# Eleven wide bf16 products added to TensorE's stream at three places of the cross attention

## The chip, the cores and the metric

One Trainium2 chip, all eight NeuronCores, each with an eighth of a batch of 64 sequences (8 sequences of 128 tokens, width 128). The metric is the device time of one launch in microseconds, that of the slowest core. In this text TensorE is PE, VectorE is DVE, ScalarE is ACT and GpSimd is POOL, as the profile calls them.

## The reference, cut to what matters

The program is a two-layer decoder. Layer 0 is causal attention, a cross attention with an MLP, and a mixture of experts; layer 1 is two selective-scan (Mamba) blocks with a memory read, a cross attention to `ctx_1024`, and a second mixture of experts. Each is followed by a layer norm. The change lies in layer 1's cross attention:

```python
def _L1_xattn_ref(q, k, v, Wq, bq, Wk, bk, Wv, bv, Wo, bo):
    query = _split_heads(q @ Wq + bq)          # 16 heads of 8
    key_ = _split_heads(k @ Wk + bk)           # 77 keys from ctx_1024
    value = _split_heads(v @ Wv + bv)
    logits = jnp.einsum('bhqd,bhkd->bhqk', query, key_) / jnp.sqrt(jnp.asarray(DEPTH, query.dtype))
    attn = jax.nn.softmax(logits, axis=-1)
    out = jnp.einsum('bhqk,bhkd->bhqd', attn, value)
    ...
    return concat @ Wo + bo
...
x = _layernorm(x + _L1_attn_ref(x, ...), axis=-1)
x = _layernorm(x + _L1_xattn_ref(x, ctx_1024, ctx_1024, ...), axis=-1)
x = _layernorm(x + _L1_ffn_ref(x, ...), axis=-1)
```

## The kernel before

Each core works on two groups (g = 0, 1) of four sequences. The phases are written by hand, engine by engine, with semaphores; the order on an engine is the order of the code, and no scheduler changes it. Neighbouring phases overlap: a phase is a generator whose steps are interleaved with the tail of the phase before and the beginning of the one after.

`cross_attention` (tiles named `xa_...`) runs in steps t. A unit n is four heads of one sequence; there are 16 units in a group, 32 in all. Step t on PE does, in this order: `turn(t - 1)`, four transposes of the probabilities into the PSUM bank `xa_pT` (L931); on even t `score_pair(t + 2)`, sixteen small products into the score banks (L918); `weigh_values` for unit t - 5, with the value products at L948 and the sums at L952; a projection if `at_step` has one for this t; and on t = 10, 14, ... `project_out` (L961, L962). `project(("x", 1, 0))` belongs to step 7: it transposes the second group's input `x` into the bank `xa_side` (L888) and waits for `normed_x`, the last layer norm of the scan phase, which DVE writes at L2751 (`r_x`). Steps 8 to 11 hold the four query projections of the second group (L890), also into `xa_side`, which ACT reads at L1012 and L1014 into `xa_full` and `xa_high` before the next may be written. `tail(t)` is what the scan phase (`ss_...`) still has to do after step t; its last product on PE, L2381, stands in step 5.

On the other engines: DVE takes the maxima of the scores (L1068) and copies three of four transposed tiles to `xa_probsT` (L1075); ACT does the exponentials (L1023) and the fourth copy (L1031), copies the second group's input to `xa_xT` (L1002), and in odd steps casts a chunk of the next phase's expert weights (L2999), whose low half POOL computes (L3011).

`keep_warm(nc, const, out, count)` at L202 issues `count` products of a 128x128 bf16 identity with a 128x512 bf16 mask into the bank `out` (L205). Nothing reads what they write. The kernel before uses it in the first layer's cross attention (`mx_warm`) and here in `turn(n)` for 6 <= n < 16, once for each, into `xa_pT` between the wait for the bank and the wait for the exponentials:

```python
wait_copied(pe, turned_there_last(n))
if 6 <= n < UNITS:
    keep_warm(nc, const, turn_bank(n)[:].rearrange("p (h t) -> p h t", h=HG), 1)
pe.wait_ge(exped, n + 1)
```

Of the kernel before, what the change touches and what calls it, by code (L numbers as in the profile page):

```python
# [58 lines left out]
class Scope:  # L59
# [18 lines left out]
    def sem(self, name):  # L78
        sem = self.sem_stack.enter_context(self.nc.semaphore(f"{self.prefix}_{name}"))
        if self.phases:  # L80
            self.phases.used.append(sem)
        return sem
# [9 lines left out]
class Phases:  # L92
# [6 lines left out]
    def begin(self):  # L99

        if self.past_stack is not None:
            self.past_stack.close()
        self.past_stack, self.past = self.stack, self.used
        self.stack, self.used = ExitStack(), []
        return self.stack
# [50 lines left out]
def after(eng, sem, count):  # L156


    if not isinstance(count, int) or count > 0:
        eng.wait_ge(sem, count)  # L160
# [41 lines left out]
def keep_warm(nc, const, out, count):  # L202

    for _ in range(count):
        nc.tensor.matmul(out, const["ident16"][:], const["causal16"][:].unsqueeze(1).to_broadcast([128, 4, T]), start=True, stop=True)  # L205
# [549 lines left out]
def cross_attention(nc, stack, phases, x, later, weights, const, streams, split, end):  # L755
# [9 lines left out]
    HG = H // 4  # L765
# [50 lines left out]
    side = s.ps("side", [128, 512])  # L816
# [5 lines left out]
    proj_ready, proj_free = sem("proj_ready"), sem("proj_free")  # L822
# [18 lines left out]
    LED, LED_SPLITS = len(at_lead), sum(1 for t in at_lead.values() if t[0] in "qk")  # L841
# [5 lines left out]
    def wait_copied(engine, n):  # L847

        after(engine, copied, n + 1 - scalar_copies(n))
        after(engine, scalar_copied, scalar_copies(n))  # L850

    def turn_bank(n):

        return side if n >= FREE_SIDE and n % 2 else pT

    def turned_there_last(n):

        return n - 2 if n >= FREE_SIDE + 2 else FREE_SIDE - 1 if n == FREE_SIDE + 1 else n - 1
# [16 lines left out]
    def tensor(pe):  # L875
        def project(tile):

            kind, g, hg = tile
            i = index[tile]
            if i == 0:  # L880
                weights.wait(pe)
                pe.wait_ge(keys_in, 32)
                pe.wait_ge(activated, BODIES)
            after(pe, proj_free, i)
            if kind == "x":
                pe.wait_ge(normed_x, G * g + G)
                for b in range(G):
                    last = nc.tensor.transpose(side[:, T * b:T * b + T], x[:, G * g + b, :], const["ident"][:])  # L888
            elif kind == "q":
                last = nc.tensor.matmul(side[:], w["wq"][:, hg, :], xT[:, g, :], start=True, stop=True)  # L890
            elif kind == "k":
                last = nc.tensor.matmul(side[:, 0:KEYS], w["wk"][:, hg, :], cT[:, g].rearrange("p b t -> p (b t)"), start=True, stop=True)
            elif kind == "v":
                for b in range(G):
                    last = nc.tensor.matmul(side[0:KV, T * b:T * b + T], cT[:, g, b, :], w["wv"][:], start=True, stop=True)
            else:
                last = nc.tensor.matmul(side[0:1, 0:D], w["bv"][:], w["wo"][:], start=True, stop=True)
            last.then_inc(proj_ready, 1)

        def score_pair(n):  # L900

            g, u = n // UNITS, n % UNITS
            b = u // 4
            if n == 0:
                pe.wait_ge(scanned, 2 * PAIRS * BODIES - 1)
                pe.wait_ge(proj_free, LED)
                pe.wait_ge(split_ok, LED_SPLITS)
            if n == 2:
                pe.wait_ge(scanned, 2 * PAIRS * BODIES)
                pe.wait_ge(weighted, PAIRS * BODIES)  # L910
            if n == UNITS:
                pe.wait_ge(proj_free, len(tiles))
                pe.wait_ge(split_ok, len(split_of))
            after(pe, exped, n - SCORES + 2)
            for hg in range(HG):
                for m in (n, n + 1):
                    j = m % 4
                    last = nc.tensor.matmul(scores[m % SCORES][:, KV * hg:KV * hg + KV], q[Q * j:Q * j + rows, g, hg, T * b:T * b + T],  # L918
                                            k[Q * j:Q * j + rows, g, hg, b, :], start=True, stop=True)
            last.then_inc(scored, 1)  # L920

        def turn(n):
# [5 lines that stand above are left out]
            if n == FREE_SIDE + 1:  # L928
                pe.wait_ge(proj_free, len(tiles))
            for hg in range(HG):  # L930
                last = nc.tensor.transpose(turn_bank(n)[0:KV, T * hg:T * hg + T], probs[:, n % 2, hg, :], const["ident"][:])  # L931
            last.then_inc(turned, 1)

        def weigh_values(at, hg):

            g, b, bank = at // G, at % G, sums[at % 2]
            if hg == 0:
                wait_copied(pe, 4 * at + 3)
                if at == 0:
                    pe.wait_ge(gated, BODIES)  # L940
                    pe.wait_ge(ones_ok, 6)
                if at == 1:
                    pe.wait_ge(remembered, BODIES // 2)
                after(pe, resid, at - 1)
                nc.tensor.matmul(bank[:, 0:2 * T], zero_row[:, 0:128], zero_row[:], start=True, stop=False)
            for j in range(4):
                n = 4 * at + j
                nc.tensor.matmul(bank[Q * j:Q * j + Q, 0:T], v[:, g, b, j, Q * hg:Q * hg + Q],  # L948
                                 probsT[:, n % TURNED, T * hg:T * hg + T], start=False, stop=False)
            for j in range(4):  # L950
                n = 4 * at + j
                last = nc.tensor.matmul(bank[Q * j:Q * j + Q, T:2 * T], ones[:, Q * hg:Q * hg + Q],  # L952
                                        probsT[:, n % TURNED, T * hg:T * hg + T], start=False, stop=hg == HG - 1)
            if hg == HG - 1:
                last.then_inc(summed, 1)

        def project_out(at):

            pe.wait_ge(normed, at + 1)
            dst = sums[at % 2][:, 2 * T:2 * T + D]  # L960
            nc.tensor.matmul(dst, const["ones_row"][0:1, 0:T], out_bias[0:1, :], start=True, stop=False)  # L961
            nc.tensor.matmul(dst, oT[:], w["wo"][:], start=False, stop=True).then_inc(y_done, 1)  # L962

        def step(t):

            if 0 <= t - 1 < LAST:
                turn(t - 1)
            if t % 2 == 0 and t + 2 < LAST:
                score_pair(t + 2)
            if 0 <= t - 5 < LAST:  # L970
                weigh_values((t - 5) // 4, (t - 5) % 4)
            if t in at_step:
                project(at_step[t])
            if t % 4 == 2 and 10 <= t < LAST + 10:
                project_out(t // 4 - 2)

        def lead(place):

            if place in at_lead:
                project(at_lead[place])  # L980

        tail, begin = yield lead
        score_pair(0)
        for t in range(LAST + LATER):
            step(t)
            tail(t)
            if t == 29:
                pe.wait_ge(past_cleared, 1)
            if t in BEGIN_PE:
                begin(BEGIN_PE.index(t))  # L990
# [141 lines left out]
    def gpsimd(pool):  # L1132
# [78 lines left out]
        inverse_deviation(1)  # L1211

    return Engines(sync, tensor, scalar, vector, gpsimd), out_ok


# [2081 lines left out]
```

## Time and profile before

| | us |
|---|---|
| median of three runs | 682.34 |
| lowest, highest | 675.27, 684.88 |
| the profiled execution's own time | 680.01 |
| span of its slowest core (core 1) | 678.2 |
| spans of all cores | 670.0 to 678.2 |

The own time of the profiled execution is 1.8 us above the span of its slowest core: the span runs from the first to the last instruction of the core. On core 1 PE was busy 80% of the span, DVE 80%, ACT 60% and POOL 57%. The profile gives for each stretch the TensorE clock that was granted, as a share of 2.4 GHz: 1.00 is 2.4 GHz and 0.50 is 1.2 GHz; a value between the two is a stretch in which it changed.

### The profile page before, as it was taken

The page shows a single profiled execution, that of the slowest core. Times are in us where ns is not written, and L with a number is a line of the kernel's source. Part 1 is how long each engine was busy: PE and PEld are TensorE (multiplying, and loading weights), DVE is VectorE, ACT ScalarE, POOL GpSimd, SP SyncE. Part 2 cuts the span into 40 slices and gives each one's busy share as a digit, 9 for nine tenths or more (in the row PEclk, how much of TensorE's full clock was granted, in tenths as well). Part 3 has the DMA queues.
Part 4 walks back from the last instruction along what each step waited for, and adds up shares of the span by engine and source line. Part 5 has one row for each costly group of instructions (what it writes and reads, how often), then busy time and mean ns, then how long its engine had stood idle before and what let it go on. Part 6 is the DMA issues. An engine that isn't in the chain of part 4 may idle for free. (4 is left out here: it accounts for less than half of the span.)

```text
span 678.2 us, 12060 instructions; the slowest of 8 cores (670.0 to 678.2 us)
## 1 busy us (share of the span) xinstructions
PE 542.2 (80%) x4017; PEld 353.3 (52%) x4017; DVE 544.6 (80%) x977; ACT 408.6 (60%) x985; POOL 388.9 (57%) x354
## 2 busy tenths in 40 slices
PE   3799987769798858776878676959687899979994
PEld 1355655326465545454655454746465656645563
DVE  2556887896675698999999999899999636987886
ACT  1566844136454775767676767666766576646562
POOL 3547145533233287878787999677995242224442
PEclk9789996779799979999889999789889887999998
DMA  6820001000000263973728170814300000000000
GB/s 157 254 58 2 2 3 32 1 0 1 2 1 1 69 182 91 267 205 125 172 97 202 50 218 34 205 43 144 106 1 0 3 1 1 3 2 1 1 17 16
DMA packets 20240, 47.02 MB, mean 69 GB/s; under 512 B 6579, under 2 KB 9476, under 8 KB 19410
## 3 DMA queue, kind: packets, MB, share of 16 engines
q1 hardware_dynamic: 20178, 46.25, 24.6%
q8 instruction: 32, 0.52, 0.3%
q14 instruction: 30, 0.25, 0.1%
HBM read 45.46 MB, written 0.79 MB: 68 GB/s over the span
## 5 line engine op out<-in xcount | busy, mean ns | idle before, releaser
L2851 POOL TENSOR_TENSOR ss_push<-ss_b_all,ss_drive 128x1024 f32<-128x1024 f32 x64 | 150.5, 2353 | 9.6 <-DVE ss_drive L2230 9.0
L2698 DVE TENSOR_TENSOR_SCAN ss_state_ps<-ss_decay_ps,ss_push 128x512 f32<-128x512 f32 x128 | 150.0, 1217 | 5.6
L2548 ACT ACTIVATE ss_decay_ps<-ss_delta,ss_neg_a 128x254 f32<-128x254 f32 x256 | 109.4, 468 | 47.9 <-DVE ss_state_ps L2698 43.5
L2709 DVE TENSOR_TENSOR ss_part<-ss_state_ps,ss_c_all 128x1024 f32<-128x1024 f32 x64 | 78.3, 1224 | 8.6 <-PE ss_y_ps L2335 6.6
L2331 PE MATMUL ss_y_ps<-ss_folded_part,w_first_ident 128*128 128x256 f32 x128 | 45.3, 438 | 36.3 <-POOL ss_folded_part L2863 36.2
L2335 PE MATMUL ss_y_ps<-ss_part,w_first_ident 128*128 128x256 f32 x256 | 70.1, 399 | 0.0
L2863 POOL TENSOR_TENSOR ss_folded_part<-ss_part 128x256 f32<-128x256 f32 x64 | 46.9, 732 | 27.1 <-DVE ss_part L2709 26.9
L2335 PEld LDWEIGHTS ss_y_ps<-ss_part,w_first_ident 128*128 128x128 f32 x256 | 51.8, 204 | 10.3 <-issue 2.3
L2063 POOL TENSOR_TENSOR em_hid_low<-em_hid,em_hid_high 128x512 f16<-128x512 f32 x24 | 27.8, 1161 | 50.2 <-ACT em_hid_high L1804 50.1
L2331 PEld LDWEIGHTS ss_y_ps<-ss_folded_part,w_first_ident 128*128 128x128 f32 x128 | 22.2, 206 | 51.4 <-POOL ss_folded_part L2863 48.3
L2063 POOL TENSOR_TENSOR gm_hid_low<-gm_hid,gm_hid_high 128x512 f16<-128x512 f32 x24 | 27.7, 1157 | 34.4 <-ACT gm_hid_high L1804 34.1
L539 ACT ACTIVATE ca_probs<-ca_scores,ca_neg_max 128x128 f32<-128x128 f32 x128 | 36.5, 388 | 14.1 <-DVE ca_neg_max L605 12.0
L1938 DVE SCALAR_TENSOR_TENSOR em_hid<-em_up_ps,w_moe_b_d_up_b,em_act_gate 128x512 f32<-128x512 f32 x32 | 23.7, 747 | 25.5 <-PE em_up_ps L1663 13.9
L1023 ACT ACTIVATE xa_probs<-xa_score,xa_neg_max 128x77 f32<-128x77 f32 x128 | 30.9, 336 | 15.8 <-DVE xa_neg_max L1068 11.2
L1796 ACT ACTIVATE em_act_gate<-em_gate_ps,w_moe_b_d_gate_b 128x512 f32<-128x512 f32 x32 | 21.9, 685 | 27.8 <-PE em_gate_ps L1663 27.5
L1796 ACT ACTIVATE gm_act_gate<-gm_gate_ps 128x512 f32<-128x512 f32 x32 | 19.1, 598 | 20.1 <-PE gm_gate_ps L1663 19.9
L1936 DVE TENSOR_TENSOR gm_hid<-gm_up_ps,gm_act_gate 128x512 f32<-128x512 f32 x32 | 21.9, 686 | 11.1 <-PE gm_up_ps L1663 10.6
L605 DVE TENSOR_REDUCE ca_neg_max<-ca_scores 128x4 f32<-128x512 f32 x32 | 21.8, 683 | 8.9 <-PE ca_scores L437 8.7
L1075 DVE COPY xa_probsT<-xa_pT 77x512 f32<-77x512 f32 x20 | 13.7, 685 | 18.7 <-PE xa_pT L931 18.7
L1804 ACT CAST gm_hid_high<-gm_hid 128x512 f16<-128x512 f32 x32 | 19.7, 614 | 11.3 <-DVE gm_hid L1936 11.2
L2287 PE MATMUL ss_side<-ss_xT,ss_w_tap 128*128 128x256 f32 x96 | 26.4, 411 | 0.0
L1804 ACT CAST em_hid_high<-em_hid 128x512 f16<-128x512 f32 x32 | 19.5, 611 | 7.4 <-DVE em_hid L1938 7.4
(441 smaller groups left out, 1535.5 us busy)
## 6 DMA issues: line engine op xcount, KB each, us to landing
ss_b_all<-bc_dram SPq DMA_DIRECT2D x32, 512.0 KB, 10.4
ss_c_all<-bc_dram SPq DMA_DIRECT2D x32, 512.0 KB, 11.5
w_moe_d_gate<-d_gate SPq DMA_DIRECT2D x1, 1024.0 KB, 10.5
w_moe_d_up<-d_up SPq DMA_DIRECT2D x1, 1024.0 KB, 13.1
w_moe_d_down<-d_down SPq DMA_DIRECT2D x1, 1024.0 KB, 14.1
w_moe_e_gate<-e_gate SPq DMA_DIRECT2D x1, 1024.0 KB, 19.0
w_moe_e_up<-e_up SPq DMA_DIRECT2D x1, 1024.0 KB, 20.7
w_moe_e_down<-e_down SPq DMA_DIRECT2D x1, 1024.0 KB, 21.9
```

The lines of the kernel that those rows point to most:

```text
L539: last = nc.scalar.activation(probs[:, u % 2, hg, :], scores[:, n % SCORES, kn * hg:kn * hg + kn], ACT.Exp, bias=neg_max[:, n % SCORES, hg ...
L1023: last = nc.scalar.activation(probs[:, n % 2, hg, :], scores[n % SCORES][:, KV * hg:KV * hg + KV], ACT.Exp, bias=neg_max[:, n % SCORES, hg ...
L1796: nc.scalar.activation(act_gate[:, k % 2, :], gate_ps[:, k % 2, :], ACT.Silu, **bias).then_inc(activated, 1)
L1804: nc.scalar.copy(hid_high[:, k % SLOTS, :], hid[:, k % 4, :]).then_inc(hid_high_ok, 1)
L2063: nc.gpsimd.tensor_tensor(hid_low[:, k % SLOTS, :], hid[:, k % 4, :], hid_high[:, k % SLOTS, :], ALU.subtract).then_inc(hid_low_pool, 1)
L2331: last = nc.tensor.matmul(y_ps[:, h, 0:N], const["ident"][:], folded_part[:, (folds(g, u) - 1) % 2, :], start=False, stop=False)
L2335: last = nc.tensor.matmul(y_ps[:, h, 0:N], const["ident"][:], part[:, u % PARTS, i, :], start=False, stop=u == UNITS - 1 and i == CH - 1)
L2548: last = nc.scalar.activation(seq(decay_at(n)[:, i, :]), seq(delta[:, slot, h, :]), ACT.Exp, scale=neg_a[:, h, CH * c + i:CH * c + i + 1])
L2698: nc.vector.tensor_tensor_scan(flat(state_ps[:, n % SLOTS]), flat(decay_at(n)), flat(push_all[:, n % PUSHES]), 0.0, ALU.mult, ALU.add).the ...
L2709: nc.vector.tensor_tensor(part[:, first:first + 2], state_ps[:], rows, ALU.mult).then_inc(weighted, 1)
L2851: nc.gpsimd.tensor_tensor(push_all[:, first:first + 2], rows, drive[:, slot].unsqueeze(2).to_broadcast([128, 2, CH, N]), ALU.mult).then_in ...
L2863: nc.gpsimd.tensor_tensor(folded_part[:, k % 2, :], part[:, u % PARTS, 0, :], part[:, u % PARTS, 1, :], ALU.add).then_inc(part_folded, 1)
```

## The change

A function `warm_side(count)` issues `count` wide bf16 products into the bank `xa_side`, after a wait for `proj_free` to reach `LED`, the 16 projections that come before the phase's first step. It is called with 2 at the head of step 6, with 5 at the head of step 7, and with 4 in `project` for the second group's input, ahead of the wait for `normed_x`. Nothing is removed and nothing else moves.

```diff
@@ project @@
             if kind == "x":
+                if g:
+                    warm_side(4)
                 pe.wait_ge(normed_x, G * g + G)
                 for b in range(G):
                     last = nc.tensor.transpose(side[:, T * b:T * b + T], x[:, G * g + b, :], const["ident"][:])
...
+        def warm_side(count):
+
+            pe.wait_ge(proj_free, LED)
+            keep_warm(nc, const, side[:].rearrange("p (h t) -> p h t", h=HG), count)
+
...
         def step(t):

+            if t in (6, 7):
+                warm_side(5 if t == 7 else 2)
             if 0 <= t - 1 < LAST:
                 turn(t - 1)
```

PE's order at the head of step 6, before and then after the change. The first two rows are the scan phase's last product, the rest is `turn(5)` and the first score product; the names of semaphores are those of the numbers they share with earlier phases.

```order
L2381 MATMUL ss_out_ps<-w_ssm1_s_read,ss_readT 128x128 [waits mx_y_ok]
L2381 MATMUL ss_out_ps<-w_ssm1_s_read,ss_readT 128x128
L931 MATMUL xa_pT<-w_first_ident,xa_probs 77x128 [waits mx_summed0,mx_hidden,mx_hidden_ok]
L931 MATMUL xa_pT<-w_first_ident,xa_probs 77x128 x3
L918 MATMUL xa_score_0<-xa_k,xa_q 128x77 [waits mx_summed0]
```

```order
L2390 MATMUL ss_out_ps<-w_ssm1_s_read,ss_readT 128x128 [waits mx_y_ok]
L2390 MATMUL ss_out_ps<-w_ssm1_s_read,ss_readT 128x128
L205 MATMUL xa_side<-r_causal16,r_ident16 128x512 [waits mx_parts1]
L205 MATMUL xa_side<-r_causal16,r_ident16 128x512
L938 MATMUL xa_pT<-w_first_ident,xa_probs 77x128 [waits mx_summed0,mx_hidden,mx_hidden_ok]
L938 MATMUL xa_pT<-w_first_ident,xa_probs 77x128 x3
L925 MATMUL xa_score_0<-xa_k,xa_q 128x77 [waits mx_summed0]
```

Two products now stand between the scan phase's last product and `turn(5)`; lines behind the added code have moved by 2 to 9.

PE's order from the end of step 6 through step 7, before and then after.

```order
L948 MATMUL xa_sums_0<-xa_probsT,xa_v 32x128 x4
L952 MATMUL xa_sums_0<-xa_probsT,xa_ones 32x128 x4
L205 MATMUL xa_pT<-r_causal16,r_ident16 128x512 [waits mx_hidden,mx_hidden_ok]
L931 MATMUL xa_pT<-w_first_ident,xa_probs 77x128 [waits mx_summed0]
L931 MATMUL xa_pT<-w_first_ident,xa_probs 77x128 x3
L948 MATMUL xa_sums_0<-xa_probsT,xa_v 32x128 x4
L952 MATMUL xa_sums_0<-xa_probsT,xa_ones 32x128 x4
L888 MATMUL xa_side<-w_first_ident,r_x 128x128 [waits mx_var_ok1,mx_parts1]
```

```order
L955 MATMUL xa_sums_0<-xa_probsT,xa_v 32x128 x4
L959 MATMUL xa_sums_0<-xa_probsT,xa_ones 32x128 x4
L205 MATMUL xa_side<-r_causal16,r_ident16 128x512 [waits mx_parts1]
L205 MATMUL xa_side<-r_causal16,r_ident16 128x512 x4
L205 MATMUL xa_pT<-r_causal16,r_ident16 128x512 [waits mx_hidden,mx_hidden_ok]
L938 MATMUL xa_pT<-w_first_ident,xa_probs 77x128 [waits mx_summed0]
L938 MATMUL xa_pT<-w_first_ident,xa_probs 77x128 x3
L955 MATMUL xa_sums_0<-xa_probsT,xa_v 32x128 x4
L959 MATMUL xa_sums_0<-xa_probsT,xa_ones 32x128 x4
L205 MATMUL xa_side<-r_causal16,r_ident16 128x512 [waits mx_parts1]
L205 MATMUL xa_side<-r_causal16,r_ident16 128x512 x3
L890 MATMUL xa_side<-w_first_ident,r_x 128x128 [waits mx_var_ok1]
```

Five products now stand ahead of the one that step 7 already had, and four ahead of the transposes of the second group's input, in front of their wait for `normed_x`.

## Rows read from the trace of the kernel before

**Rows 1.** All cores: span and mean granted TensorE clock.

```profile
core 1: 678.2 us, clock 0.919
...
core 3: 671.0 us, clock 0.930
```

**Rows 2.** Core 1, the chain that ended last: start, us, what.

```profile
543.16 2.01 PE xa_side L890 x2
...
545.59 0.85 PE xa_pT L931 x4
```

**Rows 3.** Core 1, stretches: length, busy PE, PEld, DVE, ACT, POOL (instructions), clock, DMA.

```profile
536.00:540.00 4.00, 2.77 (x24) 1.94 (x25) 3.90 (x6) 1.48 (x5) 3.10 (x4) 0.66 0.00 0
540.00:544.00 4.00, 4.00 (x33) 2.38 (x32) 1.11 (x3) 1.91 (x6) 0.00 (x0) 0.50 0.01 4
...
556.00:560.00 4.00, 2.54 (x27) 1.53 (x24) 1.26 (x2) 3.68 (x15) 3.42 (x3) 0.72 0.01 2
```

**Rows 4.** Core 3, the same view of two stretches of 13 us.

```profile
533.00:546.00 13.00, 12.31 (x82) 6.64 (x76) 5.23 (x11) 6.03 (x15) 2.20 (x2) 0.50 0.01 1
547.00:560.00 13.00, 11.33 (x138) 7.11 (x139) 6.49 (x16) 10.23 (x32) 7.22 (x7) 1.00 0.01 2
```

**Rows 5.** Core 1, PE in order of time, steps 6 and 7: start, us, what [idle before].

```profile
535.03 0.40 PE L952 MATMUL xa_sums<-xa_probsT,xa_ones 77*32 77x128 f32 x8
536.93 0.39 PE L205 MATMUL xa_pT<-r_causal,r_ident 128*128 128x512 bf16 x1 [1.50 <-DVE xa_probsT L1075]
...
538.45 0.65 PE L952 MATMUL xa_sums<-xa_probsT,xa_ones 77*32 77x128 f32 x8
539.41 1.09 PE L888 MATMUL xa_side<-w_first_ident,r_x 128*128 128x128 f32 x4 [0.30 <-DVE r_x L2751]
```

**Rows 6.** Core 1, DVE in order of time, the same steps.

```profile
536.20 0.68 DVE L1075 COPY xa_probsT<-xa_pT 77x512 f32<-77x512 f32 x1
...
536.98 2.29 DVE L2751 TENSOR_SCALAR r_x<-ss_acc,ss_mv,ss_rstd 128x128 f32<-128x128 f32 x2
```

**Rows 7.** Core 1, PE in order of time: twelve wide products in a row.

```profile
134.62 2.75 PE L205 MATMUL mx_warm<-r_causal,r_ident 128*128 128x512 bf16 x12
```

**Rows 8.** Core 3, PE in order of time: the wide products ahead of turns 6, 10, 11, 12.

```profile
531.80 0.39 PE L205 MATMUL xa_pT<-r_causal,r_ident 128*128 128x512 bf16 x1 [1.50 <-DVE xa_probsT L1075]
...
548.62 0.38 PE L205 MATMUL xa_pT<-r_causal,r_ident 128*128 128x512 bf16 x1
...
550.90 0.38 PE L205 MATMUL xa_pT<-r_causal,r_ident 128*128 128x512 bf16 x1
...
554.00 0.38 PE L205 MATMUL xa_pT<-r_causal,r_ident 128*128 128x512 bf16 x1 [1.47 <-ACT xa_probsT L1031]
```

**Rows 9.** Core 1, PE in order of time: turn 11's product, and turn 12's.

```profile
554.38 0.38 PE L205 MATMUL xa_pT<-r_causal,r_ident 128*128 128x512 bf16 x1
...
557.49 0.38 PE L205 MATMUL xa_pT<-r_causal,r_ident 128*128 128x512 bf16 x1 [1.46 <-ACT xa_probsT L1031]
```

**Rows 10.** Tile `xa_pT`, cores 1, 2, 3: min/median/max ns, first and last start.

```profile
L205 PE MATMUL xa_pT<-r_causal,r_ident x10: 376/498/634, 536.9 to 566.5; 128*128 128x512 bf16 x10
L205 PE MATMUL xa_pT<-r_causal,r_ident x10: 377/498/634, 534.4 to 563.9; 128*128 128x512 bf16 x10
L205 PE MATMUL xa_pT<-r_causal,r_ident x10: 377/389/634, 531.8 to 559.5; 128*128 128x512 bf16 x10
```

**Rows 11.** The same tile's transposes, cores 1 and 3.

```profile
L931 PE MATMUL xa_pT<-w_first_ident,xa_probs x96: 272/273/421, 523.7 to 591.2; 128*77 128x128 f32 x96
L931 PE MATMUL xa_pT<-w_first_ident,xa_probs x96: 271/273/421, 518.6 to 583.5; 128*77 128x128 f32 x96
```

**Rows 12.** Stretch 570 to 583 us, as in rows 3, of cores 0, 1, 3.

```profile
570.00:583.00 13.00, 12.78 (x219) 8.87 (x219) 12.54 (x33) 9.86 (x39) 4.61 (x5) 1.00 0.01 4
570.00:583.00 13.00, 13.00 (x222) 9.10 (x214) 11.74 (x29) 11.08 (x42) 5.16 (x6) 1.00 0.01 3
570.00:583.00 13.00, 12.78 (x201) 9.07 (x202) 12.57 (x33) 10.37 (x40) 3.46 (x4) 1.00 0.01 3
```

## Prediction

> **What bounds the kernel now.** I read the spans of all cores first. The slowest core, core 1, takes 678.2 us where core 3 takes 671.0, 7.2 us less [rows 1], and the time of a launch is the slowest core's. Then the chain of waits at the place of the change. In the second half of steps 8 to 11 it runs through TensorE: a query projection stands in it with 2.01 us, the four transposes of a turn with 0.85 us [rows 2]. So in this phase what PE takes is on the path. Then the stretches. From 540 to 544 us PE is busy for 4.00 of 4.00 us and the granted clock is 0.50, that is 1.2 GHz; from 536 to 540 it is 0.66, so it fell within that stretch, and from 556 to 560 it is 0.72, so it fell again [rows 3]. On core 3 it is 0.50 throughout the 13 us from 533 to 546 and 1.00 from 547 to 560 [rows 4]. What did PE do before it fell? Its order of time shows a pause of 1.50 us in front of turn 6's wide product at 536.93, ended by DVE's copy of the turned tile (L1075) [rows 5, 6]; core 3 has the same pause before 531.80 [rows 8]. The low stretch thus begins within about a microsecond after this pause on both cores. The second fall, on core 1 alone of the two, comes after a pause of 1.46 us before turn 12, where ACT's copy is the releaser [rows 9]; core 3 has that pause too, 1.47 us [rows 8], and keeps its clock [rows 4].
>
> **The change, part by part.** It adds eleven products, removes nothing, and touches no DMA and no queue but PE's.
>
> The price of a product. Twelve in a row took 2.75 us at the full clock, one alone 0.38 to 0.39 [rows 5, 7, 8]: (2.75 - 0.38) / 11 = 0.215 us each, its weight load beside it. At half the clock it is twice that, 0.43 us.
>
> Step 6, two products, 0.43 us. They delay turn 5, score pair 8 and a unit's value products. The one reader that could mind is DVE's copy of turn 5. But DVE reaches it at 536.20, behind the statistics of the scan's last norm, and PE has been idle since 535.43 (535.03 + 0.40) [rows 5, 6]. The delay is taken out of the pause: cost nothing, and if that cover were gone, 0.43 us.
>
> Step 7, five products, 1.08 us. They start where the pause was, now 535.43 + 0.43 = 535.86, less the 0.16 or so by which the modelled end of a matmul overstates it (0.38 against 0.215), and end by about 536.9. Turn 6 waits for DVE's copy, which ends at 536.20 + 0.68 = 536.88 [rows 6]. Cost 0, at most 0.1 us. Queued behind them on PE is turn 6 alone, and ACT and DVE wait for it as before.
>
> Step 7, four products ahead of the input, 0.86 us. PE is done with step 7's sums at 539.10 (538.45 + 0.65) at the low clock; `r_x` is ready at 536.98 + 2.29 = 539.27, and the transposes start at 539.41 [rows 5, 6]. If the clock holds, the work from 536.93 on takes less: 2.17 us now, part of it at the low clock, about 1.6 at the full one, so PE is free at some 538.5 and the four end at 539.3. Cost 0 to 0.1 us. If the clock is low, they are 4 x 0.43 = 1.72 us against the 0.30 us of pause: the input, and the query projections behind it, come 1.4 us later.
>
> What they give. They turn a pause of 1.50 us into work, and the next one of about 1 us too. The eight sums before the pause took 0.40 us and the eight of the next step 0.65 [rows 5]: the clock was still full ahead of the pause and fell just after it, so I take it that the fall goes. What is late next: the steps at the full clock. Core 3 goes from turn 6 to turn 11 in 550.90 - 531.80 = 19.1 us, mostly at 0.50. At 1.00 its two later steps take 2.28 us (550.90 - 548.62) and 3.10 (554.00 - 550.90) [rows 8]. Both contain ACT's work for a query projection, which does not depend on PE's clock; the 3.10 is the one in which ACT ends the pause. Step 6 to 7 is tied to DVE's `r_x` and keeps about 3.4 us (539.41 - 536.93 = 2.5 to the input, and 0.9 for it and the turn's product). The three steps between take 2.28 to 3.10 each, nearer the upper since each has an eviction and every second one a cast of weights on ACT; the last is 2.28. Sum: 3.4 + 3 x 3.10 + 2.28 = 15.0 us, or 12.5 with the lower price. Core 3 gains 4.1 us (up to 6.6). Core 1 has a shorter low stretch here, 554.38 - 536.93 = 17.45 us for the same five steps [rows 5, 9], and gains 2.4 us (up to 4.9).
>
> The second pause stays; no product is added there. What a fall there costs can be read off: from turn 12 to turn 15 core 1 needs 566.5 - 557.5 = 9.0 us, core 3 559.5 - 554.0 = 5.5 [rows 8 to 10], so 3.5 us. Core 2's row has core 1's shape (median 498 ns, 29.5 us from first to last, as against 389 ns and 27.7 us) [rows 10], so it fell there as well. Whether a core falls at this pause depends on where it happens to lie, since cores with the same pause differ. When all cores reach it 2.4 to 4.1 us earlier and after another history, those that escaped may fall and those that fell may escape.
>
> Does the gain reach the end? Core 1 is behind core 3 by 5.1 us at turn 6 (536.9 and 531.8), by 7.7 us at the last transposes (591.2 and 583.5), and by 7.2 us in the span [rows 1, 10, 11]. What is lost or won in this phase is kept to within 0.5 us.
>
> Sum for the profiled execution, 680.0 us. If core 1's second fall stays: 680.0 - 2.4 = 677.6. If it goes as well: 680.0 - 2.4 - 3.5 = 674.1. I take the middle, 675.9, a gain of 4.1 us. The median of the runs shown is 682.3, 2.3 above this execution; of two samples of one thing I take the middle, so 1.2 us are added: **677.0 us**.
>
> A rule that speaks against the change. From 570 to 583 us cores 0, 1 and 3 each have PE busy for 12.78 to 13.00 of 13 us, all at a granted clock of 1.00 [rows 12]. The Trainium skill (TensorE: Matmul & The Clock Gate, Part 1: The HAM clock gate) says that a current limiter takes a whole die to 13/16 of the clock when cores of it run dense matmuls together. By these rows it does not bite in this phase; by that rule filling the pauses would bring it nearer.
>
> **The rivals.**
> (a) The fall goes at step 7 but comes a few steps later, at a pause of the query projections that are now bound by ACT. For it: at the full clock PE waits for ACT's evictions in just these steps, and the pause before turn 12 shows that one of 1.46 us can do it. Against: the products inside the turns are still there, and most of these waits are shorter. The gain shrinks to the steps before the fall, about 1 us: 681.2 - 1 = 680.2 us.
> (b) Slower than before: the clock falls all the same, say since the fall has its cause in what PE did before step 6. Then the four products stand at half the clock in front of the input: +1.4 us on the path, 681.2 + 1.4 = 682.6 us. It decides from the point where the four, at 0.43 us each, outlast the 0.30 us that PE waits there. Against it: until the pause the products go at the full clock's pace, eight sums in 0.40 us at 535.03 against 0.65 at 538.45 behind it [rows 5].
> (c) The gain is real in the phase and given back in the experts that follow, as all cores arrive there at other times: about 681.2 us. The 0.5 us between the lags of cores 1 and 3 speaks against it.
> (d) The denser stream brings a clock between the two levels for the whole die. At 0.81 of the clock, some 15 us of PE's work in steps 6 to 12 would take 3.5 us more and eat the gain: 680.6 us. No row shows such a value in a stretch in which the clock holds still [rows 12]; this is the outcome that the limiter of the skill's page would give.
>
> **How the numbers follow.** The fall at step 7 goes on all cores: 0.74, divided about evenly between a slowest core that falls at turn 12 (678.8 us on the centre of 681.2) and one that does not (675.3). Rival (a) 0.10, (b) 0.08, (c) 0.06, (d) 0.02. The range: the lower price of the steps at the full clock gives 2.5 us more than my sum, 672.8; the runs of before spread from 675.3 to 684.9, some 5 us either way of their middle, and a median of a few keeps half of that. Below I go to 671.5. Above it must hold rivals (a) to (c), 682.6, and some of the spread: 683.5. Two per cent, about what a measurement of this kernel can tell from no change, is 13.6 us. No case comes near it: even both falls gone at the lower price is 8.4 us. Faster by over 2% 0.03, within 2% 0.95, slower 0.02.
>
> **What would show it.** After: no pause over 0.5 us on PE between the sums of step 6 and the input's transposes; L205 with 21 products in this phase; the granted clock 1.00 through steps 6 to 11 on all cores; the transposes of L888 and the query projections at about half of their 1.09 and 2.01 us; the stretch from turn 6 to turn 11 near 15 us on every core; and at turn 12 a pause of about 1.5 us, with a fall behind it on some cores. I am wrong if the clock is 0.50 behind the eleven products, if the input's transposes start over 0.3 us later after `r_x` than now, or if the steps at the full clock are still above 3.5 us, in which case ACT's evictions and not PE were the bound.

## The result: 1.6% slower, and the profile after

The changed kernel took 691.8 us (median of four, 685.8 to 696.7) beside 680.9 us of the kernel before: a ratio of 1.016, 95% interval 1.009 to 1.023. I had forecast 677.0 us and a range up to 683.5. Ratios leave out executions in which one die is held at a lower clock; medians are of all executions, so the two can differ, in one experiment below by much.

The three places did what was forecast. Core 1 of the changed kernel, PE in order of time, with DVE's `r_x` between, answers to [rows 5, 6]:

```profile
529.53 0.59 PE L205 MATMUL xa_side<-r_causal,r_ident 128*128 128x512 bf16 x2
...
531.32 1.25 PE L205 MATMUL xa_side<-r_causal,r_ident 128*128 128x512 bf16 x5
...
532.46 0.39 PE L205 MATMUL xa_pT<-r_causal,r_ident 128*128 128x512 bf16 x1
532.50 2.29 DVE L2760 TENSOR_SCALAR r_x<-ss_acc,ss_mv,ss_rstd 128x128 f32<-128x128 f32 x2
...
533.79 1.04 PE L205 MATMUL xa_side<-r_causal,r_ident 128*128 128x512 bf16 x4
534.84 0.66 PE L890 MATMUL xa_side<-w_first_ident,r_x 128*128 128x128 f32 x4
```

Five and two products fill the pause ahead of turn 6 (532.46 us), the four end at 534.83 just as `r_x` is ready at 534.79, and the input's transposes take 0.66 us where they took 1.09. Turn 11's product starts at 546.87, 14.4 us after turn 6's; 15.0 was forecast. It is 14.4 us on all eight cores, and none was below 1.00 of the clock on the way.

What went wrong lies one pause later. Stretches of core 1, and one of core 4, columns as in [rows 3]:

```profile
540.00:544.00 4.00, 3.81 (x34) 1.92 (x35) 2.52 (x5) 3.65 (x13) 2.34 (x3) 1.00 0.00 0
544.00:548.00 4.00, 4.00 (x46) 2.58 (x49) 1.58 (x5) 3.71 (x9) 2.24 (x2) 1.00 0.02 4
551.00:591.00 40.00, 40.00 (x376) 26.49 (x376) 21.82 (x52) 19.13 (x70) 9.22 (x9) 0.50 0.01 2
...
551.00:583.00 32.00, 31.32 (x518) 22.00 (x521) 27.93 (x64) 23.16 (x86) 9.42 (x10) 1.00 0.01 2
```

Core 1's clock fell at 550.7 us and stayed at 1.2 GHz for 41.0 us, PE busy in every one of them. Core 4 ran the same work at 1.00, 518 matmuls in 32 us against 376 in 40. The same two cores at the pause ahead of turn 12, in order of time:

```profile
549.97 0.38 PE L205 MATMUL xa_pT<-r_causal,r_ident 128*128 128x512 bf16 x1 [1.47 <-ACT xa_probsT L1040]
...
550.29 0.38 PE L205 MATMUL xa_pT<-r_causal,r_ident 128*128 128x512 bf16 x1 [1.47 <-ACT xa_probsT L1040]
```

Same pause, opposite outcome. The transposes of `xa_pT`, cores 1 and 4, first and last start, as in [rows 11], and the spans, as in [rows 1]:

```profile
L938 PE MATMUL xa_pT<-w_first_ident,xa_probs x96: 270/273/498, 518.3 to 596.6; 128*77 128x128 f32 x96
L938 PE MATMUL xa_pT<-w_first_ident,xa_probs x96: 270/273/335, 519.6 to 579.8; 128*77 128x128 f32 x96
```

```profile
core 1: 684.0 us, clock 0.905
...
core 4: 667.1 us, clock 0.933
```

From turn 12 to the last of these transposes core 1 needs 596.6 - 550.0 = 46.6 us, core 4 579.8 - 550.3 = 29.5: one fall cost 17.1 us, and the spans differ by 16.9. Seven of the eight cores fell there, for 10.2 us (core 3), 20.5 (cores 0, 6, 7), 30.7 (2, 5) and 41.0 (1); two had fallen there before, for 10.2 each. From 551 to 591 us the chain of core 1 is PE alone; two of its pieces, at half the clock:

```profile
563.82 1.07 PE xa_side L938 x4
...
567.72 0.85 PE xa_pT L938 x4
```

The launch is timed by its slowest of eight cores, so it is the longest of these stretches that counts.

### The profile page after: what moved, and what is told of

The parts are those of the page before. It is cut to its first block and busy times, and to the rows that moved or that the text cites. A ratio compares the mean times of both kernels' runs of the same rounds, so it can differ in the third digit from the quotient of the medians.

```text
span 684.0 us, 12082 instructions; the slowest of 8 cores (667.1 to 684.0 us)
## 1 busy us (share of the span) xinstructions
PE 554.2 (81%) x4028; PEld 361.5 (53%) x4028; DVE 543.3 (79%) x977; ACT 409.3 (60%) x985; POOL 388.3 (57%) x354
## 5 line engine op out<-in xcount | busy, mean ns | idle before, releaser
L2344 PE MATMUL ss_y_ps<-ss_part,w_first_ident 128*128 128x256 f32 x256 | 74.4, 418 | 0.0
L2344 PEld LDWEIGHTS ss_y_ps<-ss_part,w_first_ident 128*128 128x128 f32 x256 | 54.2, 213 | 11.2 <-issue 2.5
L2072 POOL TENSOR_TENSOR gm_hid_low<-gm_hid,gm_hid_high 128x512 f16<-128x512 f32 x24 | 27.7, 1158 | 34.4 <-ACT gm_hid_high L1813 34.1
L1084 DVE COPY xa_probsT<-xa_pT 77x512 f32<-77x512 f32 x20 | 13.7, 685 | 26.8 <-PE xa_pT L938 26.8
L1805 ACT ACTIVATE gm_act_gate<-gm_gate_ps 128x512 f32<-128x512 f32 x32 | 19.1, 597 | 20.6 <-PE gm_gate_ps L1672 20.4
L1945 DVE TENSOR_TENSOR gm_hid<-gm_up_ps,gm_act_gate 128x512 f32<-128x512 f32 x32 | 21.9, 686 | 11.1 <-PE gm_up_ps L1672 10.6
## 6 DMA issues: line engine op xcount, KB each, us to landing
w_moe_d_gate<-d_gate SPq DMA_DIRECT2D x1, 1024.0 KB, 10.2
```

What stands on the lines that cost most here:

```text
L1805: nc.scalar.activation(act_gate[:, k % 2, :], gate_ps[:, k % 2, :], ACT.Silu, **bias).then_inc(activated, 1)
L2072: nc.gpsimd.tensor_tensor(hid_low[:, k % SLOTS, :], hid[:, k % 4, :], hid_high[:, k % SLOTS, :], ALU.subtract).then_inc(hid_low_pool, 1)
L2344: last = nc.tensor.matmul(y_ps[:, h, 0:N], const["ident"][:], part[:, u % PARTS, i, :], start=False, stop=u == UNITS - 1 and i == CH - 1)
```

## The experiments

The theories were first A, the pause ahead of turn 12 makes the clock fall, and its length decides; A1, how long the clock then stays down depends on the wide products that follow; B, the added products themselves bring the low clock; and later C, whether a core falls at that pause depends on when it comes after the clock's earlier changes. "Falls" are of the eight cores of the profiled execution, their moments read from stretches of 0.25 us. Each ratio is to executions of the kernel before taken beside those of the run; their median was between 676.7 and 680.9 us.

| kernel | median us | ratio to before, interval | falls at step 6 to 8: us low | falls at turn 12: us low |
|---|---|---|---|---|
| before | 680.9 | | 8: 10.2 to 13.7 | 2: 10.2 |
| changed | 691.8 | 1.016, 1.009 to 1.023 | 0 | 7: 10.2 to 41.0 |
| gap_filled | 673.2 | 0.994, 0.991 to 0.998 | 0 | 0 |
| all_turns | 686.9 | 1.010, 1.006 to 1.015 | 0 | 7: 10.2 to 34.1 |
| only_gap12 | 676.4 | 0.995, 0.991 to 0.999 | 8: 13.6 to 13.7 | 0 |
| no_four | 689.5 | 1.003, 0.996 to 1.009 | 3: 3.4 | 5: 10.2 to 61.4 |
| burst | 680.5 | 1.003, 1.000 to 1.006 | 0 | 6: 10.2 |
| behind_pause | 676.7 | 0.996, 0.992 to 0.999 | 0 | 7: 3.4 |
| gap_no_four | 674.6 | 0.994, 0.991 to 0.997 | 0 | 0 |
| only_four | 674.3 | 0.996, 0.991 to 1.001 | 8: 3.4 | 0 |
| gap_only_four | 673.5 | 0.994, 0.991 to 0.997 | 8: 3.4 to 6.8 | 0 |
| shifted | 699.6 | 1.034, 1.025 to 1.042 | 8: 3.4 | 8: 20.5 to 61 |
| two_a_turn | 679.0 | 1.002, 0.997 to 1.006 | 0 | 7: 10.2 |
| dve_copy | 673.8 | 0.991, 0.987 to 0.994 | 0 | 0 |

The intervals of no_four, only_four and two_a_turn hold 1 and that of burst touches it, so their times alone show no difference to the kernel before; what they show is in the stretches. gap_filled, only_gap12, behind_pause, gap_no_four, gap_only_four and dve_copy have intervals that overlap.

**gap_filled.**

```diff
         def step(t):
             if t in (6, 7):
                 warm_side(5 if t == 7 else 2)
+            if t == 13:
+                pe.wait_ge(proj_free, len(tiles))
+                keep_warm(nc, const, side[:].rearrange("p (h t) -> p h t", h=HG), 6)
```

> The changed kernel with six more wide products at the head of step 13, in the pause of 1.47 us ahead of turn 12, after a wait for the last query eviction. Theory A (the pause ahead of turn 12 makes the clock fall, and behind it the low clock holds for 10 to 41 us): the second fall is gone on nearly all cores, the step from turn 12 to 16 takes about 7.0 us on all of them as on core 4 of the changed kernel, and the run is near 676 us, 15 below the changed kernel and some 5 below the kernel before. Theory B (the added products themselves bring the low clock, as a price for a denser stream): the low stretches behind turn 12 stay or grow, 690 us or more.

673.2 us. PE in order of time on core 1, and the stretch behind:

```profile
549.91 0.40 PE L959 MATMUL xa_sums<-xa_probsT,xa_ones 77*32 77x128 f32 x8
550.39 1.47 PE L205 MATMUL xa_side<-r_causal,r_ident 128*128 128x512 bf16 x6
551.80 0.38 PE L205 MATMUL xa_pT<-r_causal,r_ident 128*128 128x512 bf16 x1
```

```profile
549.00:583.00 34.00, 33.50 (x528) 22.99 (x530) 26.95 (x63) 26.40 (x96) 11.49 (x11) 1.00 0.01 3
```

The six stand where the pause was and turn 12 comes when it would have. More products and a faster kernel: theory B is out. It does not end the falls: all eight cores fell at 583 to 595 us, where the experts' first products stand, for 3.4 us each. Over ten executions the median of all core spans is 668.0 us, against 672.6 for the kernel before, 4.6 less.

**all_turns.** `if 6 <= n < UNITS:` in `turn` becomes `if 6 <= n < LAST:`.

> The changed kernel with the one wide product of a turn kept for turns 16 to 31 too, 16 more products, 0.215 us each at the full clock (3.4 us in all, on the path). Theory A in the form that the clock stays low behind turn 16 because the steps there hold no wide product: the fall at turn 12 stays, but no low stretch lasts longer than 10 to 14 us, and the run is near 683 us. If what PE does behind turn 16 has nothing to do with the length: low stretches of 20 to 41 us as in the changed kernel, and 695 us. Theory B: 695 us or more.

One a turn was not enough: 10.2 us on one core, but 34.1 on core 0, whose stretch reads

```profile
552.00:585.50 33.50, 33.50 (x288) 21.34 (x286) 16.07 (x37) 14.64 (x52) 5.92 (x6) 0.50 0.01 1
```

The run, 686.9 us, lies between the two expectations, and the bound of 14 us was missed.

**only_gap12.** The kernel before with the three added lines of gap_filled.

> The kernel before with only the six wide products in the pause ahead of turn 12, none of the eleven. Theory A: the low stretch of 10 to 14 us from step 7 on stays on all cores, the second one (two of eight cores before) is gone: 3 us below the kernel before where its slowest core had the second fall, 677 us. Theory B: slower than the kernel before, like the changed kernel.

676.4 us, as expected: the first low stretch stays on all cores, 13.6 to 13.7 us, and none falls at turn 12. By the medians the eleven products are worth some 3 us once the second pause is filled; the ratios of the two kernels, 0.994 and 0.995, do not separate them.

**no_four.** Without the two lines `if g: warm_side(4)`.

> The changed kernel without the four products ahead of the second group's input; the two of step 6 and the five of step 7 stay. Theory A: if the pause of 1.50 us ahead of turn 6 alone is the cause of the first fall, the first fall stays away and the run is like the changed kernel's, near 690 us, with the long low stretches behind turn 12. If the four are needed, the fall comes back at step 7 or 8, and the run is like the kernel before, near 681 us.

Neither outcome alone. Three cores fell 2.0 to 2.1 us after the start of the input's transposes, for 3.4 us only; the five others held until turn 12 and fell there, core 0 for 61.4 us. Where the four had stood there is a pause of 1.08 us, on every core. The input's transposes of core 1, which fell early, and a stretch of core 0:

```profile
536.73 0.63 PE L888 MATMUL xa_side<-w_first_ident,r_x 128*128 128x128 f32 x4 [1.08 <-DVE r_x L2758]
```

```profile
554.00:600.00 46.00, 46.00 (x431) 30.65 (x431) 25.00 (x57) 21.55 (x80) 9.22 (x9) 0.50 0.01 2
```

The time is not settled: the median of ten, 689.5 us, is like the changed kernel's, while the ratio, 1.003, rests on four executions at 679.0 to 683.8 us. I go by the stretches here. The three cores that fell early reached turn 12 14.3 to 14.5 us after their fall, with the full pause of 1.47 us, and did not fall there, a first sign of theory C.

**burst.** In `turn`, for 6 <= n < 20, the count 1 becomes `1 if n < 14 else 4`.

> The changed kernel with four wide products in place of one (or none) in turns 14 to 19, 22 more, 0.215 us each at the full clock (4.7 us, on the path where PE is never idle). Theory A1 (the clock comes back from 1.2 GHz only when the stream holds enough wide products; behind turn 16 it holds none, and one a turn was too few): the fall at turn 12 stays, every low stretch from it ends within 10 to 14 us, and no core has one of 20 to 41; the run is near 684 us. If the width has nothing to do with it: stretches of 20 to 41 us stay, and the run is at 696 us.

Six cores fell at turn 12 and each was low for 10.2 us, none longer; 680.5 us. Core 0:

```profile
550.50:560.00 9.50, 9.50 (x76) 5.56 (x76) 4.63 (x10) 3.62 (x14) 2.31 (x2) 0.50 0.00 1
561.00:600.00 39.00, 37.37 (x542) 24.58 (x540) 31.26 (x84) 23.61 (x78) 7.58 (x9) 1.00 0.01 2
```

Twenty-two products more than in the changed kernel, some 4.7 us of PE, and 9 to 11 us less in all (by the ratios and by the medians): what stands behind the fall sets how long it lasts. The ten executions lie within 1.6 us (679.6 to 681.2).

**behind_pause.** In `turn`, the count becomes `7 if n == 12 else 1`.

> The changed kernel with the six wide products of the gap-filled one put behind the pause, in turn 12 after its wait for ACT's copy, and not into it. Theory A (the pause of 1.47 us is what makes the clock fall): the pause stays, the clock falls after it on most cores as in the changed kernel, and the run is at 688 to 692 us. Rival (it is the six wide products as such that keep the clock up, wherever in step 13 they stand): no fall, and 675 us as with the gap filled, plus 1.3 us for products that nothing hides.

Each theory was half right. PE on core 3, and its stretches:

```profile
549.32 2.92 PE L205 MATMUL xa_pT<-r_causal,r_ident 128*128 128x512 bf16 x7 [1.47 <-ACT xa_probsT L1040]
552.03 1.06 PE L938 MATMUL xa_pT<-w_first_ident,xa_probs 128*77 128x128 f32 x4
```

```profile
546.00:549.50 3.50, 2.03 (x31) 1.20 (x30) 0.84 (x2) 3.20 (x11) 1.57 (x2) 1.00 0.00 0
549.75:552.75 3.00, 3.00 (x10) 1.54 (x8) 0.00 (x0) 0.79 (x3) 1.60 (x2) 0.50 0.01 3
553.25:583.00 29.75, 29.32 (x476) 20.69 (x475) 25.89 (x60) 22.16 (x83) 8.08 (x8) 1.00 0.01 3
```

The pause is there and seven cores fell after it: the pause makes the fall, and products behind it do not prevent it. But the clock was back after 3.4 us on all seven, and the run is at 676.7 us, not at 688 to 692. Beside gap_filled this is the plainest test of the pause: the same six products, and turn 12's first product 17.5 us after turn 6's in both, but seven of eight cores fell with the pause and none with it filled. From turn 11 to turn 13 core 3 took 554.1 - 546.4 = 7.7 us, core 4, which did not fall, 558.7 - 552.7 = 6.0: the fall that costs up to 17 us on a core of the changed kernel costs 1.7 here.

**gap_no_four.** gap_filled without the two lines of the four.

> The gap-filled kernel without the four products ahead of the second group's input: two, five and six are left. Without the four the first fall came later, on some cores only. If the four matter: a low stretch in steps 7 to 11 on several cores and 676 to 678 us. If they do not: 673 us, as with them.

No fall in steps 7 to 11 and none at turn 12; 674.6 us against 673.2, ratios 0.994 both. With the later pause filled, this comparison does not show that the four are needed. Up to step 12 the order on PE is that of no_four, where three of eight cores fell early and here none, so the order alone does not settle whether a core falls.

**only_four.** Without the two lines in `step`.

> The changed kernel with the four products ahead of the second group's input alone, without the two of step 6 and the five of step 7. The pause of 1.50 us ahead of turn 6 stays. Theory A: the clock falls there on nearly all cores as in the kernel before, the four then stand at half the clock in front of the input (1.4 us later), and since the low stretch and its recovery cover the steps up to 11, few cores fall at turn 12: near 681 us, at most 1.5 us above the kernel before. Theory B (added wide products as such make it slow): above the kernel before by more, 685 us.

The expectation was 7 us too high. Core 1, PE in order of time, and stretches:

```profile
533.49 0.39 PE L205 MATMUL xa_pT<-r_causal,r_ident 128*128 128x512 bf16 x1 [1.50 <-DVE xa_probsT L1082]
...
535.22 1.89 PE L205 MATMUL xa_side<-r_causal,r_ident 128*128 128x512 bf16 x4
536.90 1.03 PE L890 MATMUL xa_side<-w_first_ident,r_x 128*128 128x128 f32 x4
...
551.90 0.38 PE L205 MATMUL xa_pT<-r_causal,r_ident 128*128 128x512 bf16 x1 [1.47 <-ACT xa_probsT L1038]
```

```profile
534.50:537.50 3.00, 3.00 (x23) 1.59 (x16) 2.69 (x5) 0.00 (x0) 1.24 (x2) 0.50 0.02 5
538.00:583.00 45.00, 42.87 (x631) 28.57 (x633) 32.17 (x74) 36.07 (x122) 16.09 (x15) 1.00 0.01 2
```

All eight fell at the pause of 1.50 us, the four ran at half the clock and put the input 0.9 us later (3.41 us behind turn 6's product, where [rows 5] have 2.48; my rival (b) had priced that at 1.4). But the low stretch was 3.4 us where it had been 10.2 to 13.7, and at turn 12 nobody fell, with the full pause of 1.47 us. So the length of the pause alone does not decide. In three of the ten executions core 7's span was 679.1 to 679.5 us, where it was 668.9 to 673.0 in the others; none of the three was profiled, and what happened in them is not known.

**shifted.** only_four with the count in `turn` at `11 if n == 9 else 1`.

> The kernel with only the four products ahead of the second group's input, and ten more wide products in turn 9 (2.15 us at the full clock), so that the pause ahead of turn 12 comes some 2 us later after the first fall and return; nothing else between the two is changed. Theory C (whether a core falls at the pause ahead of turn 12 is decided by when it comes, counted from the core's earlier changes of the clock): the falls at turn 12 come back on most cores, with low stretches of 10 us or more, and the run is above 680 us. Rival (a stream with more wide products before the pause protects it): still no fall at turn 12, 676 us.

PE and stretches of core 0:

```profile
544.12 2.54 PE L205 MATMUL xa_pT<-r_causal,r_ident 128*128 128x512 bf16 x11
...
555.02 0.38 PE L205 MATMUL xa_pT<-r_causal,r_ident 128*128 128x512 bf16 x1 [1.47 <-ACT xa_probsT L1038]
```

```profile
540.00:555.00 15.00, 13.46 (x139) 7.39 (x140) 5.81 (x12) 11.71 (x33) 5.94 (x6) 1.00 0.00 1
556.25:597.00 40.75, 40.75 (x386) 26.97 (x378) 22.06 (x52) 19.05 (x70) 9.21 (x9) 0.50 0.01 2
```

Eight of eight fell, up to 61 us low, 699.6 us (median of three): as theory C said, and against the rival, since ten more wide products stood before the pause. Across kernels the order is clean. From a core's fall at step 6 to the product that ends the pause at turn 12 it is 14.3 to 14.5 us on the three cores of no_four (0 of 3 fell again), 17.2 to 17.8 us in only_four (0 of 8), 19.3 to 20.2 us on cores 1 and 2 of the kernel before and on all of shifted (10 of 10), and 21.3 to 21.5 us on the other six of the kernel before (0 of 6). So some two microseconds lie between no fall and a fall. One of these moves was made by an edit, from only_four to shifted; the others are differences found between kernels and cores.

**gap_only_four.** only_four with the three added lines of gap_filled.

> The kernel before with the four products ahead of the second group's input and the six in the pause ahead of turn 12; the two of step 6 and the five of step 7 are left out. The fall ahead of turn 6 stays and lasts 3.4 us, since the four wide products stand in it; with the four alone the kernel was at 674.3 us with no fall at turn 12 on the profiled cores. If the six only guard against that fall: 673 to 674 us and fewer cores above 675 us.

673.5 us, against 674.3: as expected, and nothing between it and only_four or gap_filled that can be measured.

**two_a_turn.** In `turn`, for 6 <= n < 24, the count 1 becomes `1 if n < 12 else 2`.

> The changed kernel with two wide products in each of turns 12 to 23, 20 more (4.3 us at the full clock). One a turn up to turn 31 left low stretches of 10 to 34 us, four a turn in turns 14 to 19 ended all of them after 10.2 us. Theory A1 (the number of wide products decides when the clock comes back): between the two, most low stretches 10 us and none above 20; 682 us.

Seven cores fell and all were low for 10.2 us; 679.0 us, 3 below the expectation. With one product a turn (all_turns) up to 34.1 us, with none behind turn 15 (changed) up to 41.0, with two or four 10.2, with seven at once 3.4: A1 holds as an order of five kernels. Its ends are clear; between none and one a turn the lengths overlap, with one profiled execution of each.

**dve_copy.**

```diff
-    by_scalar = lambda n: n % 4 == 3
-    scalar_copies = lambda n: (n + 1) // 4
+    by_scalar = lambda n: n % 4 == 3 and n != 11
+    scalar_copies = lambda n: (n + 1) // 4 - (1 if n >= 11 else 0)
```

> The changed kernel with turn 11's tile copied by VectorE and no longer by ScalarE, which stands behind a query eviction and the exponentials there; no product is added or taken away. The wide product of turn 12 can then start some 0.7 us behind the sums of step 12, where it waits 1.47 us now. Theory A (the length of the pause ahead of turn 12 makes the clock fall): no or few falls at turn 12, no long low stretches, 673 to 676 us. If it is not the pause but the lack of added wide products at this place: falls on most cores and 690 us as in the changed kernel.

PE in order of time on core 0, and its stretch:

```profile
548.95 0.40 PE L959 MATMUL xa_sums<-xa_probsT,xa_ones 77*32 77x128 f32 x8
549.31 0.39 PE L205 MATMUL xa_pT<-r_causal,r_ident 128*128 128x512 bf16 x1
550.27 0.66 PE L938 MATMUL xa_pT<-w_first_ident,xa_probs 128*77 128x128 f32 x4 [0.57 <-ACT xa_probs L1032]
```

```profile
532.00:590.00 58.00, 55.03 (x781) 35.36 (x772) 45.55 (x109) 40.13 (x130) 19.18 (x19) 1.00 0.01 2
```

No product added, the pause of 1.47 us is gone but for 0.57 us behind the wide product, no core fell, and the ratio 0.991 (0.987 to 0.994) is the lowest, though its interval overlaps that of gap_filled. It agrees with theory A, and shows that no added product is needed at this place. It does not test the length by itself: turn 12's product also comes 1.5 us earlier behind turn 6's (16.0 us, not 17.5), so length and moment changed together.

Taken together: in the five kernels with the eleven products and the full pause of 1.47 us (changed, all_turns, burst, behind_pause, two_a_turn) 34 of 40 cores fell at turn 12; in the three that fill the pause ahead of turn 6 and also fill or shorten this one (gap_filled, gap_no_four, dve_copy) none of 24 did.

## Why the prediction was wrong, by its steps

- **The price of a product and its cover**: right. 0.215 us each, all eleven in pauses, the input's transposes at once behind `r_x`.
- **The fall at step 6 goes on all cores**: right, 0 of 8 where it had been 8 of 8.
- **The steps at the full clock**, 15.0 us forecast: 14.4. The gain of this term, 4.1 us for a core like core 3, was 4.7 (19.1 - 14.4), and gap_filled bears it out: the median of its core spans came down by 4.6.
- **The second pause: how many cores fall.** I wrote that those that escaped may fall and those that fell may escape, and gave the two halves the same chance. It was seven of eight (34 of 40 over five kernels). With eight cores and a time set by the slowest, an even chance per core is nearly a certainty for the launch; I had weighed one core.
- **The second pause: the price of a fall.** This is the step that failed, "so 3.5 us". It measured 17.1 us on core 1. The 3.5 was read from a stretch of 10.2 us, on core 1, that ended 1.5 us behind the last turn with a wide product, and was taken as the price of any fall there. In the kernel before the two falls came 0.24 and 0.26 us behind turn 12's product; after the change core 3's came 0.38 us behind it and was also low for 10.2, but the six others, at 0.40 to 0.75 us, went on for 20.5 to 41.0 us, into turns 16 and later, which carry none. That the later fall is what missed the early return is my reading of these moments; no run tested it by itself. burst, two_a_turn and behind_pause show that the products behind a fall set its length; all_turns that one a turn does not suffice.
- **Rivals.** None of the four had it. (a) put a later fall at about 1 us of remaining gain; it named the right mechanism, a fall one pause on, and not its price. (b), a fall in spite of the products, did not occur. (d): core 4 held 1.00 with PE busy 31.32 of 32.00 us, so there was no sign of a third level in the profiled execution. (c), a gain given back in the experts, did not occur: the 17.1 us between cores 1 and 4 stand in their spans as 16.9.
- **The gain reaches the end**: right in the kernels in which it was not lost before: spans follow the phase.
- **The signs.** Those for being right came out: on core 1 the input's transposes start 0.05 us behind `r_x`, the clock is 1.00 on all cores up to turn 12, and some fall behind it. Of those for being wrong one step just passed its mark, turn 9 to turn 10 with 3.55 us against 3.5. No sign named the length of the low stretch, and there the time was lost.

The sum as it should have stood: core 1 gains 3.0 us in the steps up to turn 11 (17.45 - 14.4) and saves its old second fall, 3.5, but pays 17.1 for the new one, 10.6 us more in all. From turn 6's product to the end of its span it took 678.2 - 536.9 = 141.3 us before and 684.0 - 532.5 = 151.5 after. Its span grew by 5.8 us only, as it reached turn 6 4.4 us earlier in that execution.

Open: why a pause of 1.47 us lets the clock fall at one distance from its last fall and not at another, what set the distance on cores that had not fallen in this phase, and whether an added product between the two pauses would have served as well as one in them. A kernel with a shorter pause at an unchanged moment was not tried; gap_filled has the moment unchanged and the pause filled.

## What to carry to other kernels

A wide product that keeps PE's clock up in one pause moves the question to the next pause: count them all, and look at what stands behind each, because a core that falls ahead of a long run of narrow products can stay at half the clock for tens of microseconds while it looks fully busy. Removing the pause itself (here by a copy on another engine) did as well as filling it, with no product added. Where a pause has to stay, wide products soon behind it can shorten the low stretch: seven did in behind_pause, and four in only_four. With eight cores and the slowest one timed, price the worst stretch and not the mean one.

## What the runs showed of the hardware

TensorE stayed at 1.2 GHz through 41.0 us on core 1 of the changed kernel and about 61 us on core 0 of shifted, busy throughout, on a stream of 32-column products, transposes and small score products. The Trainium skill (TensorE: Matmul & The Clock Gate, Part 1: The HAM clock gate) says that throttled is the default and that activity releases it. Here being busy alone did not release it for 41.0 us, while with wide products right behind the fall it was back after 3.4 us. One pause of about 1.5 us was enough for a fall on 8 of 8 cores of the kernel before at step 6, and on 34 of 40 at turn 12 behind the change; it was not on six of eight cores of the kernel before at turn 12.
